# New order of work within a step of a three-layer gated attention block

### What is the reference?

```python
x = x + tanh(g_xattn[0]) * xattn0(layernorm(x), ctx, ctx, mask)   # softmax(clip(q k / 4), masked) v, then @ wo.T
x = x + tanh(g_ffn[0])   * ffn0(layernorm(x))                     # c = f*c + i*g over the steps; tanh(x wo + c uo)
x = x + tanh(g_xattn[1]) * xattn1(layernorm(x), ctx, ctx, group_prob, mask)  # (softmax(q k / 4) * group_prob) v
x = x + tanh(g_ffn[1])   * ffn1(layernorm(x))   # self attention without mask + sum over the top 2 of 8 experts
```

### What does the change do?

No operation is added or removed; the tiles and the arithmetic stay. What changes is the order of calls on TensorE, VectorE, ScalarE and GpSimd in all three layers, and one wait on SyncE: in layers two and three the stack loads of sequence n follow the first shift move of m. The load of the given probability matrix follows another event, and moves to the end of its step. The diff, cut, shows the waits first, then the orders, by engine and layer; those of GpSimd, of ScalarE in layers one and three, and of VectorE in layer three are left out.

```diff
-            def load_stacks(L, slot, n):
+            def load_stacks(L, slot, n, m):
...
                 sp.wait_ge(scores_made.sem, scores_made.at(L, n - 2))
+                if L > 0 and m is not None:
+                    sp.wait_ge(shift_moved.sem, shift_moved.at(L, m, 16))
                 queries = q_stack[:, slot].rearrange("p j t -> p (j t)").bitcast(F32)
...
             def load_group(slot, n):
-                pool.wait_ge(probs_g_ready.sem, probs_g_ready.at(1, n - 2))
+                pool.wait_ge(probs_g_ready.sem, probs_g_ready.at(1, n - 1, 1))
...
@@ ScalarE, second_layer @@
                     exponential(1, l, 4)
                     exponential(1, l, 5)
+                if m is not None:
+                    shift_half_turned(1, m, 0)
+                if l is not None:
                     exponential(1, l, 6)
+                if m is not None:
+                    move_half(1, slot, m, 0)
+                if l is not None:
                     exponential(1, l, 7)
-                if m is not None:
-                    shift_half_turned(1, m, 0)
-                    move_half(1, slot, m, 0)
-                if l is not None:
-                    attended_half(1, l, 0)
                 if p is not None:
                     previous_tanh(p)
                 if l is not None:
...
                 if l is not None:
                     turned_back(1, l)
                 if m is not None:
-                    move_half(1, slot, m, 1)
                     exponential(1, m, 2)
                     exponential(1, m, 3)
+                    move_half(1, slot, m, 1)
 
...
@@ VectorE, first_layer @@
                     normalised(0, p)
+                if m is not None:
+                    clip(slot, m, 2)
                 if l is not None:
                     add_bias(0, l)
                     add_rows(0, l)
-                if m is not None:
-                    clip(slot, m, 2)
-                if l is not None:
                     cell_stats(l)
+                if m is not None:
+                    clip(slot, m, 3)
                 if n is not None:
                     values(0, 1 - slot, n)
-                if m is not None:
-                    clip(slot, m, 3)
 
...
@@ VectorE, second_layer @@
                     queries_low(1, n)
                 if m is not None:
                     shift_half(1, m, 0)
-                if n is not None:
-                    keys_low(1, n)
                 if l is not None:
                     group(1 - slot, l, 4)
                     group(1 - slot, l, 5)
+                if n is not None:
+                    keys_low(1, n)
+                if l is not None:
                     group(1 - slot, l, 6)
+                if m is not None:
+                    maximum(1, m, 4)
+                if l is not None:
                     group(1 - slot, l, 7)
                 if m is not None:
-                    maximum(1, m, 4)
                     maximum(1, m, 5)
-                if n is not None:
-                    values(1, 1 - slot, n)
...
                     normalised(1, p)
+                if n is not None:
+                    values(1, 1 - slot, n)
+                if l is not None:
+                    add_bias(1, l)
                 if m is not None:
                     group(slot, m, 2)
                 if l is not None:
-                    add_bias(1, l)
+                    add_rows(1, l)
                 if m is not None:
                     group(slot, m, 3)
-                if l is not None:
-                    add_rows(1, l)
...
@@ TensorE, first_layer @@
             def first_layer(slot, m, n, l, r, p):
+                if l is not None:
+                    products(0, 1 - slot, l, 2)
                 if m is not None:
                     tops(0, slot, m, 0, l)
+                if n is not None:
+                    turn_rows(0, n)
+                if m is not None:
                     tops(0, slot, m, 1, l)
-                if n is not None:
-                    turn_rows(0, n)
-                if m is not None:
-                    tops(0, slot, m, 2, l)
-                    tops(0, slot, m, 3, l)
                 if r is not None:
                     turn_recurrent(r)
+                if m is not None:
+                    tops(0, slot, m, 2, l)
+                if n is not None:
+                    keys(0, n)
+                if m is not None:
+                    tops(0, slot, m, 3, l)
                 if l is not None:
                     second(0, 1 - slot, l, 4, m)
-                    products(0, 1 - slot, l, 2)
+                if n is not None:
+                    queries(0, n)
+                if l is not None:
                     second(0, 1 - slot, l, 5, m)
                     second(0, 1 - slot, l, 6, m)
                 if n is not None:
-                    queries(0, n)
+                    vals(0, n)
                 if l is not None:
                     second(0, 1 - slot, l, 7, m)
+                if r is not None:
+                    gate_half(r, 0, 0)
                 if m is not None:
                     tops(0, slot, m, 4, l)
-                if n is not None:
-                    keys(0, n)
-                if m is not None:
                     tops(0, slot, m, 5, l)
-                    tops(0, slot, m, 6, l)
                 if l is not None:
                     products(0, 1 - slot, l, 4)
                     products(0, 1 - slot, l, 6)
                 if m is not None:
+                    shift_half(0, m, n, l, 0)
+                    tops(0, slot, m, 6, l)
                     tops(0, slot, m, 7, l)
-                    shift_half(0, m, n, l, 0)
-                if r is not None:
-                    gate_half(r, 0, 0)
                 if l is not None:
...
@@ TensorE, second_layer @@
                     second(1, 1 - slot, l, 5, m)
                     products(1, 1 - slot, l, 2)
+                if m is not None:
+                    shift_half(1, m, n, l, 0)
+                if l is not None:
                     second(1, 1 - slot, l, 6, m)
                     second(1, 1 - slot, l, 7, m)
+                if m is not None:
+                    tops(1, slot, m, 4, l)
+                if l is not None:
+                    products(1, 1 - slot, l, 4)
+                if m is not None:
+                    tops(1, slot, m, 5, l)
+                    tops(1, slot, m, 6, l)
+                if l is not None:
+                    products(1, 1 - slot, l, 6)
+                if m is not None:
+                    tops(1, slot, m, 7, l)
+                if l is not None:
+                    turn_attended_tile(1, l, m, 0)
+                if m is not None:
+                    second(1, slot, m, 0, m)
+                    second(1, slot, m, 1, m)
+                if l is not None:
+                    turn_attended_tile(1, l, m, 1)
                 if n is not None:
                     vals(1, n)
                 if m is not None:
-                    shift_half(1, m, n, l, 0)
-                    tops(1, slot, m, 4, l)
-                if l is not None:
-                    products(1, 1 - slot, l, 4)
-                if m is not None:
-                    tops(1, slot, m, 5, l)
-                if l is not None:
-                    products(1, 1 - slot, l, 6)
-                if m is not None:
-                    tops(1, slot, m, 6, l)
-                    tops(1, slot, m, 7, l)
-                if l is not None:
-                    turn_attended_tile(1, l, m, 0)
-                if m is not None:
-                    second(1, slot, m, 0, m)
-                if l is not None:
-                    turn_attended_tile(1, l, m, 1)
-                if m is not None:
-                    second(1, slot, m, 1, m)
+                    shift_half(1, m, n, l, 1)
                     second(1, slot, m, 2, m)
-                    shift_half(1, m, n, l, 1)
                 if l is not None:
...
@@ TensorE, third_layer @@
                 if l is not None:
                     products(2, 1 - slot, l, 6)
...
-                    queries_half(n, 1 - slot, 1)
                 if l is not None:
                     second(2, 1 - slot, l, 11, m)
+                if m is not None:
+                    shift_half(2, m, n, l, 0)
+                if l is not None:
+                    second(2, 1 - slot, l, 12, m)
                     products(2, 1 - slot, l, 8)
-                    second(2, 1 - slot, l, 12, m)
...
+                if m is not None:
+                    expert(slot, m, l, 2, 0)
+                if l is not None:
+                    second(2, 1 - slot, l, 15, m)
+                if m is not None:
+                    tops(2, slot, m, 8, l)
+                if l is not None:
+                    products(2, 1 - slot, l, 12)
+                    products(2, 1 - slot, l, 14)
+                if m is not None:
...
-                    products(2, 1 - slot, l, 12)
...
```

(85 more changed lines are left out.)

123 lines of the change are left out of this document (48 added, 75 removed).

### What did one profiled run look like?

One profiled execution on the slowest core, in us unless ns is written; L12 is line 12 of the kernel. 1 busy time (PEld: TensorE's weight loads), 2 busy tenths in 40 slices (PEclk: granted clock), 3 DMA queues, 4 the chain that ended last, 5 costly groups with the idle time before them and its releaser, 6 DMA issues.

```text
span 2765.2 us, 62543 instructions
## 1 busy us (share of the span) xinstructions
PE 2561.9 (93%) x18696; PEld 1981.1 (72%) x18696; DVE 1993.5 (72%) x4792; ACT 1305.0 (47%) x2826; POOL 1047.5 (38%) x1173
## 2 busy tenths in 40 slices
PE   4999999999999578998999897799999999999998
PEld 3788888888887456666666664577777777777775
DVE  6777777777775168877777775577777777777775
ACT  2444444444444134444444342355566565655655
POOL 4345444444543455544454440222222222222221
PEclk7999999999999799999999998899999999999999
DMA  5644545444452176666666562454445544455442
GB/s 147 158 127 119 137 121 130 119 129 128 120 136 60 51 183 185 172 173 159 166 176 162 154 171 56 118 113 100 107 100 121 116 103 107 103 123 114 103 100 59
DMA packets 221900, 347.51 MB, mean 126 GB/s; under 512 B 64680, under 2 KB 182080, under 8 KB 209536
## 3 DMA queue, kind: packets, MB, share of 16 engines
q1 hardware_dynamic: 187408, 255.30, 37.8%
q0 software_dynamic: 28672, 86.28, 11.4%
q10 hardware_dynamic: 5744, 4.98, 0.6%
HBM read 218.51 MB, written 124.78 MB: 124 GB/s over the span
## 4 chain that ended last, share of the span: by engine, by line
PE 84%; DMA 6%; DVE 4%; issue 2%; ACT 2%; POOL 1%; SPq 1%; ACTq 0%; DVEq 0%; POOLq 0%
PE dense L1431 25%; PE score L1431 23%; PE work L1431 17%; PE o_ps L1431 10%; DMA q_stack<-shift_t 4%; PE work L1443 3%; PE work L1579 2%; PE work L1667 2%; ACT shift_t L806 1%; PE dense L1667 1%; DMA k_stack<-k_d 1%; DVE probs L1113 1%; DVE top L1082 1%; ACT att_n L816 1%; PE dense L1443 0%
## 5 line engine op out<-in xcount | busy, mean ns | idle before, releaser
L1082 DVE TENSOR_REDUCE top<-score 128x4 f32<-128x480 f32 (+1 forms) x1024 | 662.0, 671 | 334.3 <-PE score L1431 326.2
L784 ACT ACTIVATE probs<-score 128x512 f32<-128x512 f32 (+1 forms) x768 | 434.2, 596 | 296.0 <-PE score L1431 269.3
L1431 PE MATMUL score<-k_stack,q_stack 96*128 96x240 f32 (+1 forms) x1536 | 491.1, 392 | 8.9 <-DMA k_stack<-k_d 7.1
L1431 PE MATMUL dense<-parts_w,turned_parts 128*128 128x512 f32 (+1 forms) x1920 | 497.7, 379 | 0.0
L1431 PE MATMUL score<-q_stack,k_stack 100*120 100x256 f32 (+1 forms) x2048 | 447.2, 317 | 36.9 <-DMA q_stack<-shift_t 32.9
L1431 PEld LDWEIGHTS score<-q_stack,k_stack 100*120 100x120 f32 (+1 forms) x2048 | 322.9, 188 | 144.0 <-issue 51.2
L1431 PEld LDWEIGHTS score<-k_stack,q_stack 96*128 96x128 f32 x1536 | 301.9, 197 | 78.6 <-DVE top L1082 38.0
L1431 PEld LDWEIGHTS dense<-parts_w,turned_parts 128*128 128x128 f32 x1920 | 315.3, 190 | 35.6 <-issue 0.4
L1431 PE MATMUL dense<-turned_parts,parts_w 128*128 128x256 f32 x2304 | 312.3, 288 | 6.0 <-POOL turned_parts L541 6.0
L623 POOL TENSOR_TENSOR rstd<-var_eps,neg_half 128x2 f32<-128x2 f32 x96 | 83.1, 866 | 560.0 <-DVE var_eps L1045 560.0
L1431 PEld LDWEIGHTS dense<-turned_parts,parts_w 128*128 128x128 f32 x2304 | 289.6, 192 | 7.7 <-POOL turned_parts L541 6.9
(11 more groups left out here) (154 smaller groups left out, 4387.1 us busy)
## 6 DMA issues: line engine op xcount, KB each, us to landing
q_d<-qhl SPq DMA_DIRECT2D x192, 256.0 KB, 2.2
q_stack<-q_d SPq DMA_DIRECT2D x96, 512.0 KB, 4.7
q_stack<-q_d SPq DMA_DIRECT2D x96, 256.0 KB, 5.5
k_stack<-k_d SPq DMA_DIRECT2D x192, 128.0 KB, 7.3
k_stack<-k_d SPq DMA_DIRECT2D x384, 60.0 KB, 5.1
x_d<-y SPq DMA_DIRECT2D x64, 256.0 KB, 3.0
x_in<-x_d POOLq DMA_DIRECT2D x64, 256.0 KB, 3.8
x_res<-x_d POOLq DMA_DIRECT2D x64, 256.0 KB, 3.3
```

The source lines that it names most:

```text
L784: act.activation(at, score[0:KQ[L], u % 2, :], ACT.Exp, scale=SCALE).then_inc(probs_ready.sem, 1)
L1082: dve.tensor_reduce(top[:, t, heads * j:heads * (j + 1)], score[:, u % 2, 0:heads * keys].rearrange("p (h k) -> p h k", h=heads), AX.X, AL ...
L1431: return pe.matmul(dst, lhs, rhs, start=start, stop=stop, skip_group_check=True)
```

### How long did it take before?

| what | value |
|---|---|
| median of 3 runs | 2762.27 us |
| the profiled execution | 2766.71 us, its span 2765.2 us, mean granted clock 0.967 |
| busy, share of the span | PE 93%, PEld 72%, DVE 72%, ACT 47%, POOL 38% |
| chain that ended last | PE 84%, DMA 6%, DVE 4%, issue 2%, ACT 2% |
| of it, the shift moves (DMA q_stack<-shift_t) | 4% |
| 60 to 300 us, 300 to 860 us (layer one) | PE busy 233.49 of 240, 555.67 of 560, clock 0.99 and 1.00 |
| 1700 to 1840 us (layer three, first steps) | PE busy 109.77 of 140, clock 0.85 |
| 2100 to 2700 us (layer three) | PE busy 600.00 of 600, clock 1.00 |

### What happened to the run time?

Change in run time: -2.6%.

The changed kernel takes 2693.99 us (median of 4 runs, 2693.61 to 2698.52) beside 2765.16 us for the kernel before on the same chip (2759.48 to 2774.59). The ratio is 0.9743, with a 95% interval of 0.9712 to 0.9774. The forecast of 2702 us (2662 to 2752) holds it.

The account below looks back on a forecast made before the run. The matrix engine was taken to bound the kernel, idling in layer two before shift moves. 2762 - 32 (waits) - 8 (clock) - 25 (product joins) + 5 (new waits) = 2702 us, range 2662 to 2752 us.

Parts of the forecast that it names:

- shift moves and the turn-back, 32 us: Layer two: of 27.0 us waiting for shift rows and 17.2 us for the turn-back, 32 us were counted as gone.
- 8 us by the clock: Layer two: fewer gaps raise the granted clock from 0.96, giving back half of 0.03 of 605.74 us of matmul.
- Loads held off the DMA engines: Large stack loads wait until the first move has landed; counted within the 32 us, with no size of its own.
- Blocks of products side by side, 0.34 us a join: Layers one and three: joining two product blocks saves 2 x 0.57 - 1.00 + 0.20 = 0.34 us.
- Two joins gained in layer three, 22 us of the 33 counted: Layer three gains two joins per step, layer one gains one; 3 x 32 x 0.34 = 33 us, 25 counted.
- Layers one and three bound by TensorE: The matrix engine is busy nearly all the time there, so only new waits can eat the joins' 25 us.
- New waits, 5 us: Layer one's first product needs the just-made fourth exponential; layer two's stack loads start later; together 5 us added.
- The forecast's way to a slower kernel: Held-back stack loads land 3 us late, adding 96 us (layer two) or 192 us (layer three too); slower, chance 0.09.
- the 25: Layers one and three: 25 us counted of the 33 us from three product joins per step over 32 steps.

### Why was the prediction right, and where its steps were not?

The changed kernel took 2693.99 us beside 2765.16, ratio 0.9743 (0.9712 to 0.9774); 2702 us was forecast. The main cause is that TensorE no longer stands at two places where it waited for other engines. In layer one 33.2 us went, and 23.0 us of them came back with a single block of 12 gate matmuls put back to its old place. In layer two 32.6 us went (TensorE's wait for shift moves fell from 27.0 to 0.4 us), and 31.4 us of them went also when the new orders were run without the new wait on the stack loads. Layer three gave 7.3 us.

- **Layer two: shift moves and the turn-back, 32 us, and 8 us by the clock** (half of 0.03 of 605.74 us is 9.1 us; 8 was used). Right in mechanism, somewhat large in size: 40 us forecast, 32.6 us measured. TensorE's wait for the moves fell from 27.0 to 0.4 us, and the wait for the copy behind the second transpose from 17.2 to 3.7 us. Part was given back as short waits on exponentials (7.4 us), on the masked products (5.3 us) and on the attended copy (5.2 us), so idle time fell by 24.8 us where 32 were forecast; busy time fell by 7.3 us as the granted clock rose from 0.96 to 0.99. Part of this was not forecast at all: one step went from 28.9 to 22.4 us, as a cast of VectorE that had taken 4.29 us beside two operations of GpSimd took 0.3 to 0.4 us once GpSimd's came after it. All three traces with the old orders in layer two have that long step (28.4 to 30.4 us), and none of the five with the new. The rest of the loss had not been spread evenly: three steps of 24.6 to 25.8 us, each with a move of 5.7 to 6.1 us and a clock below 1.00, stood among steps of 21.7 to 22.2 us. The Trainium skill's page "TensorE: Matmul & The Clock Gate", section "HAM oscillation", describes a kernel whose TensorE waits for DMA between tiles and starts the next tile at the low clock; the trace agrees: behind a wait of 2.25 us for a move the granted clock of 3 us stretches was 0.75, then 0.50 (the lower level, 1.2 GHz), and 1.00 again some 9 us after the wait.
- **Loads held off the DMA engines.** The forecast lumped this with the early transpose. The runs part them. In the old order the held loads alone took layer two from 695.8 to 676.3 us and TensorE's wait for moves off the list. In the new order they do nothing in layer two (664.4 us without, 663.2 with), as the move is no longer waited for. In layer three they are worth 6.9 us (1113.7 without, 1106.8 with), and there they only undo a wait that the new order brings: 7.1 us of waits for moves without them, 1.8 us in the kernel before. The page "DMA: Bandwidth & Descriptors" of the Trainium skill, section "Issuing engines are not separate DMA queues", states that transfers issued by ScalarE and SyncE run on the same 16 DMA engines and interleave; the run with the held loads alone agrees: ScalarE's 16 KB moves had taken 4.3 to 6.1 us with SyncE's loads beside them, and landed within 2.22 to 2.34 us in 24 of 25 steps when the loads stood aside.
- **Blocks of products side by side, 0.34 us a join.** Right in layer one: with the two blocks parted again, and ScalarE's copy put back to fit, the step grew by 0.33 us and the layer by 9.5 us.
- **Two joins gained in layer three, 22 us of the 33 counted.** This step failed in size: the step of layer three went from 31.30 to 31.10 us, 0.2 us where two joins at 0.34 us were counted, some 6 us in all. The order made this gain: all four traces with the new orders and the loads held have a step of 31.10 to 31.12 us, and held loads in the old order left it at 31.31 us. The price of one join was not the fault: the score unit in front of a block that stands alone and the one behind it each take 0.34 us from start to start, against 0.24 elsewhere, and 2 x 0.57 - 1.00 + 2 x 0.10 is again 0.34 us. The product blocks of a step went from 4.42 to 4.21 us. What was left out is that the new order parts other blocks of the same full-precision kind: the transpose of the next rows had stood right behind products 4, and the second shift transpose behind products 0 and 2; now both stand alone. Counted in the order, a step has 11 separate runs of full-precision blocks before and after. That the parted blocks cost what the joins saved at their borders fits these times; no run moved them one by one.
- **Layers one and three bound by TensorE, so only the joins count.** This step failed too, the other way. Layer one was read as full because TensorE was busy 555.67 of 560 us, and one join there was counted at 11 us. It lost 33.2 us. Moving one gate half back to its old place gave 23.0 us back (step 26.73 us against 25.73 with it and 26.84 before). That block stands between the last score unit of the previous sequence and the maxima of the next; without it TensorE stands until VectorE has read the score banks (0.26 and 0.15 us of idle time behind VectorE, and spacings of 0.86 and 0.55 us where they are 0.44 and 0.22 us with it); in the kernel before VectorE was busy 7.63 of 8.00 us there. Most of this waiting lies inside recorded matmuls, as the spacings show it and the idle time does not. The Trainium skill's page "Trainium Kernel Development and Optimization", section "Performance Expectations", calls matmul busy time a bad metric for the distance to the roofline because matmuls are pipelined; the trace agrees, with 99% busy at 26.84 us a step and 99% at 25.73. Reordering VectorE alone, clip 7 ahead of the shift rows, left the step at 26.90 us: the wait moved by a few blocks. The parts do not add: the gate block is worth 1.00 us a step and the join 0.33 us, and both together the step lost 1.11 us.
- **New waits, 5 us.** The fourth exponential of a step was ready for the early products: in layer one the two blocks together take 1.00 us from start to start, the bare cost. Stack loads that begin later did not come late: TensorE's waits for them in layer two were 3.8 us before and 4.2 us after. Still, new short waits in layer two came to more than the 5 us, as told above. The forecast's way to a slower kernel, loads landing after the next step wants them, did not occur.

That the total came within 8 us is partly luck, as errors met: layer one gave 33.2 us where a third of the 25 was meant for it, layer three 7.3 us where two thirds were, and layer two 32.6 us where 40 were.

What stays open: how much of layer two's 32.6 us belongs to each of the two transposes, which were not moved one by one; why the cast took 4.29 us, for which the trace shows only that GpSimd was at work; and some 11 us of layer two's time before vary from run to run (695.8 and 684.9 us with the same orders in that layer). With the new orders it was 662.1 to 666.6 us in five traces, so the gain of layer two is 18 to 34 us.

### What carries over to other kernels?

Where TensorE is recorded as busy throughout, measure the start-to-start time of each block in a repeating step: a block that costs more in one place than in another (keys 1.09 against 0.88 us here) may hold a hidden wait, and independent work moved in front of it can be worth that wait. Count the neighbours that a reordering parts as well as those it joins. When a call moves on one engine, look at which in-order queues wait for it: one block of products moved on TensorE cost 1.88 us a step, and 0.33 us once ScalarE's copy moved with it. A wait that stays away in a changed kernel may be held away by another part of the change: take the parts out one by one in the new order too.

### What did the runs show of the hardware?

- Two blocks of 8 products (each output in its own 32 rows) take 1.00 us side by side and 0.57 us each alone; parting one join cost 0.33 us a step.
- A score unit of 2 matmuls takes 0.24 us from start to start away from full-precision blocks, 0.34 us with a full-precision block right behind or right in front of it, and 0.44 us between two of them.
- A 16 KB move landed within 2.22 to 2.34 us in 24 of 25 steps when the stack loads waited for it, and took 4.3 to 6.1 us beside them.
- A cast of 8x256 elements on VectorE took 4.29 us while GpSimd was in two operations, and 0.28 to 0.40 us otherwise.
- A 16 KB move that took 4.3 to 5.0 us in most steps of layer two took 5.7 to 6.1 us in some, and between 1242 and 1472 us only in those did the granted clock fall below 1.00 (0.93, 0.87 and 0.87 over the step), which made a 22 us step one of 24.6 to 25.8 us.
